# Products of a zero tile ahead of the first transposes, the layernorm's start put in another order, and two stages of products moved

**Profiler page.** One profiled execution on the slowest core, in us unless ns is written; L12 is line 12 of the kernel. 1 busy time (PEld: TensorE's weight loads), 2 busy tenths in 40 slices (PEclk: granted clock), 3 DMA queues, 4 the chain that ended last, 5 costly groups with the idle time before them and its releaser, 6 DMA issues.

```text
span 181.5 us, 3146 instructions; the slowest of 8 cores (175.4 to 181.5 us)
## 1 busy us (share of the span) xinstructions
PE 162.0 (89%) x1221; PEld 125.4 (69%) x1221; DVE 104.0 (57%) x194; ACT 77.3 (43%) x184; POOL 91.4 (50%) x73
## 2 busy tenths in 40 slices
PE   0199999999889999868999999997999999999980
PEld 0175678787765757544977958986687797998940
DVE  0856429326784779862791888645529786404220
ACT  2010660634684446222705669999022742222200
POOL 1593000000262298952652799979606499714740
PEclk9999999999999999996999999999789999999999
DMA  5899999999998204544280256996000000000003
GB/s 143 194 341 357 304 309 324 329 353 317 312 198 260 109 0 107 107 115 130 37 199 29 87 175 171 248 225 142 4 0 4 4 0 0 4 0 0 0 0 119
DMA packets 10387, 26.11 MB, mean 144 GB/s; under 512 B 1618, under 2 KB 4946, under 8 KB 9604
## 3 DMA queue, kind: packets, MB, share of 16 engines
q1 hardware_dynamic: 8756, 18.70, 35.5%
q0 software_dynamic: 1296, 6.85, 13.5%
q10 hardware_dynamic: 320, 0.36, 0.6%
HBM read 23.81 MB, written 2.10 MB: 143 GB/s over the span
## 4 chain that ended last, share of the span: by engine, by line
PE 69%; DMA 7%; DVE 5%; ACT 5%; SPq 4%; POOL 4%; issue 2%; POOLq 1%; ACTq 0%; DVEq 0%
PE ps L705 10%; PE ps L1270 6%; PE ps L1351 6%; DMA kb<-qk_dram 5%; PE ps L1299 4%; PE ps L769 4%; SPq L962 4%; PE ps L1330 3%; PE ps L1331 3%; POOL qk L975 3%; PE ps L1332 3%; PE ps L1289 3%; PE ps L807 3%; PE ps L819 2%; PE ps L784 2%; PE ps L1278 2%
## 5 line engine op out<-in xcount | busy, mean ns | idle before, releaser
L992 POOL TENSOR_TENSOR gu_lo<-gu,gu_hi 128x1024 fp32r<-128x1024 f32 x10 | 26.1, 2617 | 11.8 <-ACT gu_hi L1057 11.6
L352 POOL TENSOR_TENSOR prob<-prob,rsum 128x512 f32<-128x512 f32 x8 | 8.9, 1110 | 41.3 <-DVE rsum L594 41.2
L1330 PE MATMUL ps<-x_hi,gu_hi 128*128 128x256 f32 x80 | 25.2, 316 | 0.0
L1331 PE MATMUL ps<-x_lo,gu_hi 128*128 128x256 f32 x80 | 22.6, 283 | 0.0
L1332 PE MATMUL ps<-x_hi,gu_lo 128*128 128x256 f32 x80 | 22.5, 281 | 0.0
L705 PE MATMUL ps<-xT,w_conv 128*128 128x256 f32 x72 | 19.2, 427 | 0.2 <-ACT xT L431 0.2
L705 PEld LDWEIGHTS ps<-xT,w_conv 128*128 128x128 f32 x72 | 15.0, 213 | 4.7 <-issue 2.1
L1195 DVE SCALAR_TENSOR_TENSOR gs<-th,ps 128x256 f32<-128x256 f32 x11 | 4.7, 426 | 23.3 <-ACT th L1084 23.3
L1330 PEld LDWEIGHTS ps<-x_hi,gu_hi 128*128 128x128 f32 x80 | 15.2, 191 | 2.0 <-issue 1.7
L1331 PEld LDWEIGHTS ps<-x_lo,gu_hi 128*128 128x128 f32 x80 | 15.3, 191 | 1.6 <-issue 1.5
L407 ACT ACTIVATE prob<-ps,nmx 128x128 f32<-128x128 f32 x32 | 11.4, 368 | 11.5 <-DVE nmx L588 11.4
(11 more groups left out here) (152 smaller groups left out, 339.6 us busy)
## 6 DMA issues: line engine op xcount, KB each, us to landing
w<-w_in SPq DMA_DIRECT2D x3, 1024.0 KB, 12.0
w_rest<-w_rest_in SPq DMA_DIRECT2D x5, 512.0 KB, 20.5
w_conv<-w_conv_in SPq DMA_DIRECT2D x4, 576.0 KB, 11.9
qk_dram<-qk SPq DMA_DIRECT2D x8, 192.0 KB, 2.3
qb<-qk_dram SPq DMA_DIRECT2D x6, 256.0 KB, 5.3
kb<-qk_dram SPq DMA_DIRECT2D x6, 256.0 KB, 8.5
pk<-gu_packed_in SPq DMA_DIRECT2D x4, 352.0 KB, 11.8
w_rest<-w_rest_in SPq DMA_DIRECT2D x1, 1024.0 KB, 20.3
```

What stands on the lines that cost most here:

```text
L992: pool.tensor_tensor(gu_lo[:, :, 2 * m * P:2 * (m + 1) * P], v, gu_hi[:, (m - SPLIT) % N_HI, :, :].bitcast(F32), ALU.subtract).then_inc(s_ ...
L1330: pe.matmul(bank, high, x_hi[:, k, :], start=(k == 0), stop=False)
L1331: pe.matmul(bank, high, x_lo[:, k, :], start=False, stop=False)
```

**Old kernel.**

| what | value |
|---|---|
| time, median of 3 runs | 181.84 us (180.12 to 183.04) |
| the profiled execution | 183.28 us, span of its slowest core (core 7) 181.5 us |
| spans of the other cores | 175.4 to 178.1 us |
| mean granted TensorE clock | 0.979 on core 7, 0.990 to 1.000 on the others |
| busy share, core 7 | PE 89%, DVE 57%, POOL 50%, ACT 43% |
| first tile of x: issued, lands | 0.74 us, 3.1 us later |
| VectorE's index arithmetic, then first statistics | 4.08 to 5.42 us, then from 5.42 us |
| first rstd on GpSimd, normalised tile 0 | 7.41 us, 8.01 to 8.56 us |
| GpSimd clears kh | 3.97 us, from 10.34 us |
| granted clock in 78:80, 80:82, 82:84, 84:86 us, core 7 | 1.00, 0.95, 0.50, 0.70 |
| PE idle in 120:127 us, core 0, core 1, core 7's wait for kb | 1.21 us, 1.31 us, 1.11 us |

**Reference program.**

```python
x = x + _L0_attn_ref(xn, ...) + _L0_ffn_ref(xn, ...)   # xn = _layernorm(x)
# L0_attn: a convolution of 3 taps (512 -> 3 * 128), q, k, v of 16 heads of 64,
#   causal attention in blocks of 128, out projection, projection to 512
# L0_ffn: xn @ W_base.T, a router over 8 experts, LoRA products of rank 16
xn = _layernorm(x)
x = x + _L1_attn_ref(xn, ...) + _L1_ffn_ref(xn, ...)
# L1_attn: q, k, v (512 -> 512); per token a softmax over 32 x 32 head pairs
#   scores = einsum('bshd,bstd->bsht', q, k); context = probs @ v
# L1_ffn: w = scales[g_idx] * (nibble - (zero[g_idx] + 1));
#   h = silu(x @ w_gate) * (x @ w_up); h @ w_d        (512 -> 2 x 1376 -> 512)
```

**Modification.** TensorE multiplies a zero tile ten times once the first tile of x has landed, and once more after the transposes of tile 0 and of tile 2. GpSimd clears the zero tile and kh at the start, ahead of the reciprocal roots and the index gathers. VectorE takes the statistics of x first and places the steps of the index arithmetic between them; the choice of scales (transpose, copy) moves from ahead of the transposes to after the second step of the convolution, and the groups of scales each one step later. At the end of layer 0 TensorE multiplies the bf16 identity by itself 10, 6 and 10 times ahead of products that wait for ScalarE, and `added(1)` moves behind the transposes of layer 1's first tile. In layer 1 the down products go ahead of the scores.

```diff
@@ -162,6 +162,7 @@
         ("probT", [P, 2, HG * P], F32), ("qh", [P, NPAIR, L], F32), ("vh", [P, NBLK, H0 * DH0], F32), ("a", [P, L], F32),
         ("har", [P, NT, AR], F32), ("hT", [P, L], F32), ("brow", [P, D], F32)))
     o, brow2, neg = at.row(at.stage + KEYS_AT + 6 * GU_COLS, (("o", [P, NPAIR, L], F32), ("brow2", [P, D], F32), ("neg", [P, HG * P], BF16)))
+    blank = at("blank", [P, D], BF16, at.stage + KEYS_AT + 6 * GU_COLS)
     tab, = at.row(at.stage + 4 * (KD * LC + 3 * L + 2 * NPAIR * L), (("tab", [P, GU_COLS // 2], F32),))
     near, chosen = at.row(at.stage + 4 * (KD * LC + 3 * L + 2 * NPAIR * L + 3 * HG * P + 2 * HG * P + NPAIR * L), (
         ("near", [P, KD, P // KD], F32), ("chosen", [P, P], F32)))
@@ -200,7 +201,7 @@
     res_in, packed_in = sem("res_in"), [sem(f"packed_in{k}") for k in range(KD)]
     gu_in = [sem(f"gu_in{k}") for k in range(KD)]
     tab_in, choice_chain, group_full, group_out = (sem(n) for n in "tab_in choice_chain group_full group_out".split())
-    zeroed, kh_zeroed, mhalf_set, brow_ready = sem("zeroed"), sem("kh_zeroed"), sem("mhalf_set"), sem("brow_ready")
+    blank_set, zeroed, kh_zeroed, mhalf_set, brow_ready = sem("blank_set"), sem("zeroed"), sem("kh_zeroed"), sem("mhalf_set"), sem("brow_ready")
     index_chain, index_ready, gu_nib, gu_z_turned, gu_z_split, gu_sum = (
         sem(n) for n in "index_chain index_ready gu_nib gu_z_turned gu_z_split gu_sum".split())
     gu_made, base_read = keep["gu_made"], sem("base_read")
@@ -217,16 +218,18 @@
     res_ready, base_full, x1_ready, st1_done = sem("res_ready"), keep["base_full"], sem("x1_ready"), keep["st1_done"]
 
     N_CONST = 4
+    N_WARM, N_BRIDGE = 10, 1
 
     S_ROUTER = (0, 1, 2, 3, 4, 5)
     R_STEPS = 13
 
     S_BASE = (4, 6)
+    N_SHORT, N_LONG = 6, 10
     I_STEPS = 4
 
     SELECTED = 2
     GROUPS = ((0, 512), (512, 1024), (1024, GU_COLS // 2))
-    GROUP_AFTER = (1, 3, 5)
+    GROUP_AFTER, TURNED_AFTER = (2, 4, 6), 1
     S_GATHER = {1: 3}
     S_RESIDUAL = 4
     S_ADAPTERS = 7
@@ -329,21 +332,21 @@
             first, table = (GU_COLS, gu_zeros) if k < SELECTED else (0, gu_table)
             pool.indirect_dma_start(gu[:, k, first:GU_ROW], None, table, bass.IndirectOffsetOnAxis(idx[:, k:k + 1], 0)).then_inc(gu_in[k], 16)
 
+        pool.memset(blank[:], 0.0).then_inc(blank_set, 1)
         pool.memset(mv[:], 0.0).then_inc(zeroed, 1)
         pool.memset(mhalf[:], -0.5).then_inc(mhalf_set, 1)
         pool.memset(near[:], 0.0).then_inc(mhalf_set, 1)
+        for half in range(2):
+            pool.memset(kh[half * DH0:(half + 1) * DH0, :, 1 - half, :], 0.0).then_inc(kh_zeroed, 1)
+            pool.wait_ge(kh_zeroed, half + 1)
         pool.wait_ge(mhalf_set, 2)
-        pool.wait_ge(index_ready, 1)
-        gather(0)
         for n, c in enumerate((slice(0, 1), slice(1, NTC))):
             pool.wait_ge(ve_ready, n + 1)
             pool.tensor_tensor(rstd[:, c], veps[:, c], mhalf[:, c], ALU.pow).then_inc(rstd_ready, 1)
-        for k in range(1, SELECTED):
+        pool.wait_ge(index_ready, 1)
+        for k in range(SELECTED):
             gather(k)
         pool.wait_ge(xn_ready, NTC)
-        for half in range(2):
-            pool.memset(kh[half * DH0:(half + 1) * DH0, :, 1 - half, :], 0.0).then_inc(kh_zeroed, 1)
-            pool.wait_ge(kh_zeroed, half + 1)
         pool.wait_ge(conv_in[1], 16)
         gather(SELECTED)
         for s in range(STEPS):
@@ -420,8 +423,6 @@
         act.dma_start(xin[0:P, 1, :], x[P:2 * P, :]).then_inc(x_in[1], 16)
         for r in range(KD):
             act.dma_start(tab[P // KD * r:P // KD * r + G_GU, :], gu_table[:, r % 2 * GU_COLS // 2:(r % 2 + 1) * GU_COLS // 2]).then_inc(tab_in, 16)
-        act.wait_ge(choice_chain, 2)
-        act.activation(chosen[:], ps[:, XT, 0:P], ACT.Copy).then_inc(choice_chain, 1)
         def projected(t):
             act.wait_ge(wo_done, t + 1)
             act.activation(a[:, t * P:(t + 1) * P], ps[:, mm_bank("wo"), t * P:(t + 1) * P], ACT.Identity, bias=bias(B_O)).then_inc(a_ready, 1)
@@ -429,6 +430,8 @@
         for k in range(0, KD, 2):
             act.wait_ge(xt_done, k + 1)
             act.activation(xT[:, k, :], ps[:, XT + k, 0:LC], ACT.Copy).then_inc(xT_act, 1)
+        act.wait_ge(choice_chain, 2)
+        act.activation(chosen[:], ps[:, BASE + 1, 0:P], ACT.Copy).then_inc(choice_chain, 1)
         for n in range(len(GROUPS)):
             spread_out(n)
         act.wait_ge(const_in, 16 * N_CONST)
@@ -481,12 +484,17 @@
 
             dve.wait_ge(zeroed, 1)
             stats_of(0)
+            index_read()
+            moments_of(0)
+            index_below()
+            guarded(0, 1, 1)
             stats_of(1)
-            moments_of(0)
-            guarded(0, 1, 1)
+            index_wrapped()
             stats_of(2)
             moments_of(1)
+            index_bounded()
             moments_of(2)
+            index_made()
             guarded(1, NTC, 2)
             for t in range(NTC):
                 v = xin[0:tile_rows(t), t, :]
@@ -501,22 +509,30 @@
                 e = dve.tensor_scalar(near[:, 2 * k:2 * k + 2, 0:G_GU], groups, gf[:, k:k + 1], None, ALU.is_equal)
             e.then_inc(choice_chain, 1)
 
-        def indices():
-
-            def step(n, ins):
-                ins.then_inc(index_chain, 1)
-                dve.wait_ge(index_chain, n)
-
+        index_parts = ((slice(0, KD), G_GU), (slice(KD, KD + FT), G_D))
+
+        def index_read():
             dve.wait_ge(index_loaded, 16)
-            step(1, dve.tensor_copy(gf[:], gi))
-            parts = ((slice(0, KD), G_GU), (slice(KD, KD + FT), G_D))
-            for c, g in parts:
+            dve.tensor_copy(gf[:], gi).then_inc(index_chain, 1)
+
+        def index_below():
+            dve.wait_ge(index_chain, 1)
+            for c, g in index_parts:
                 e = dve.tensor_scalar(gn[:, c], gf[:, c], 0.0, float(g), ALU.is_lt, ALU.mult)
-            step(2, e)
-            step(3, dve.tensor_tensor(gf[:], gf[:], gn[:], ALU.add))
-            for c, g in parts:
+            e.then_inc(index_chain, 1)
+
+        def index_wrapped():
+            dve.wait_ge(index_chain, 2)
+            dve.tensor_tensor(gf[:], gf[:], gn[:], ALU.add).then_inc(index_chain, 1)
+
+        def index_bounded():
+            dve.wait_ge(index_chain, 3)
+            for c, g in index_parts:
                 e = dve.tensor_scalar(gf[:, c], gf[:, c], 0.0, float(g - 1), ALU.max, ALU.min)
-            step(I_STEPS, e)
+            e.then_inc(index_chain, 1)
+
+        def index_made():
+            dve.wait_ge(index_chain, I_STEPS)
             dve.tensor_copy(idx[:], gf[:]).then_inc(index_ready, 1)
 
         def odd_keys(hg):
@@ -615,12 +631,12 @@
 
         keep["tile_steps"] = (tile_sum, tile_moments)
 
-        indices()
-        choose()
         norm()
         for k in range(1, KD, 2):
             dve.wait_ge(xt_done, k + 1)
             dve.tensor_copy(xT[:, k, :], ps[:, XT + k, 0:LC]).then_inc(xT_dve, 1)
+        choose()
+
         def prepared(k):
             gu_nibbles(dve, k)
             gu_turned(dve, k)
@@ -669,7 +685,19 @@
                     gu_scaled(dve, SELECTED, half)
 
     def on_pe(pe):
+        def idle_products(n):
+            for _ in range(n):
+                pe.matmul(ps[:, MM, :], blank[:, 0:P], blank[:], start=True, stop=True)
+
+        def choice_turned():
+            pe.wait_ge(choice_chain, 1)
+            pe.transpose(ps[:, BASE + 1, 0:P], near[:].rearrange("p r g -> p (r g)"), idf[:]).then_inc(choice_chain, 1)
+
         def transposes_in():
+            pe.wait_ge(blank_set, 1)
+            pe.wait_ge(x_in[0], 16)
+            idle_products(N_WARM)
+            pe.wait_ge(ident_in, 16)
             for t in range(NTC):
                 pe.wait_ge(xn_ready, t + 1)
                 for k in range(KD):
@@ -677,6 +705,8 @@
                     last = pe.transpose(ps[:, XT + k, t * P:t * P + r], xin[0:r, t, k * P:(k + 1) * P], idf[0:r, 0:r])
                     if t == NTC - 1:
                         last.then_inc(xt_done, 1)
+                if t != 1:
+                    idle_products(N_BRIDGE)
 
         def scales_chosen(n):
             first, end = GROUPS[n]
@@ -684,6 +714,7 @@
                 own = slice(P // KD * r, P // KD * r + G_GU)
                 if n == 0:
                     pe.wait_ge(tab_in, 16 * KD)
+                    pe.wait_ge(choice_chain, 3)
                     pe.wait_ge(xT_act, r // 2 + 1)
                     pe.wait_ge(xT_dve, (r + 1) // 2)
                 else:
@@ -705,6 +736,8 @@
                         last = pe.matmul(ps[:, CONV[m], 0:L], w_conv[:, c + m * W:c + (m + 1) * W], xT[:, k, j:j + L], start=first, stop=end)
                         if end:
                             last.then_inc(conv_full, 1)
+                    if j * KD + k == TURNED_AFTER:
+                        choice_turned()
                     if j * KD + k in GROUP_AFTER:
```

(21 more changed lines are left out.)

**Estimate beforehand.** TensorE was taken to bound the kernel nearly throughout; three terms summed to 5.8 us, up to 8.3 us on core 7, counted as 6.5 us after GpSimd's and VectorE's chains take something back: 175.4 us, range 172.6 to 178.4 us.

**Outcome.** The changed kernel takes 194.31 us (median of four executions, 193.75 to 195.09) against 181.48 us for the kernel before, 7.1% more by these medians. The profiled execution took 193.75 us, with a span of 191.9 us on its slowest core.

What follows compares the result with a forecast made beforehand.

Steps and rivals of the forecast that it cites:

- The start: Before and in the first convolution products: full rate beforehand saves 2.7 us, convolution starts perhaps 1.3 us earlier; together about 3.8 us.
- the seam of the layers: Between layers 0 and 1: moved transposes hide in the wait for ScalarE; about 0.9 us everywhere, another 0.9 on core 7.
- the wait for the keys: Layer 1, before the scores: down product fills the 1.11 us wait for kb; about 1.1 us, up to 1.6 more on core 7.
- The sum: Whole kernel, start, seam and kb wait together: 5.8 us where the clock holds, up to 8.3 us on core 7.
- The strongest objection: Half rate lasts until about 17 us regardless, another core loses clock later: about 180 us, no change; chance within 2% 0.13.

**Why the prediction was wrong.**

**Main cause.** The ten products of the zero tile make TensorE's granted clock fall to 0.81 at 14 to 16 us on two to eight of the cores, for 159 to 162 us on the six fallen cores that were traced. With all products of the zero tile taken out of the changed kernel and nothing else, it took 176.02 us and no core of four executions fell; with them it takes 194.31 us and fallen cores were in all six. Ten such products added to the kernel before, and nothing else, made cores fall in three of five executions, which then took 195.80 to 198.17 us. With all that the change does after 70 us taken back and its start left as it is, cores fell in five of six executions (196.60 us). That the zero products are the cause is shown by these runs. How they act is shown less firmly. It is likely that the convolution has a part: brought to the full rate before it starts, it multiplies real data at full density from 10 us on. With four small zero products after each of its first nine products, at the same full rate, no pair of cores fell in six executions (177.46 us); this ran on another chip, where the changed kernel was not run.

The Trainium skill (TensorE: Matmul & The Clock Gate, the note on a peak-current limiter) states that once three cores of a die run dense products, the whole die is taken to 13/16 of the clock, 1.95 GHz, within about 5 to 20 us, and that all-zero operands don't trip this. The trace agrees on the value (0.81) and nearly on the onset, 4.4 us after the convolution's start on core 6. On the operands, zeros in the first nine products of the convolution went with 4 fallen pairs of 24 on one chip, against 16 of 24 in the changed kernel. By the same note of the Trainium skill dense products on three cores are enough, the whole die goes down together and the limit holds while the load lasts; here the kernel without zero products kept 1.00 on core 0 with TensorE busy for 147.14 of 150 us, cores 6 and 7 of the changed kernel fell while 4 and 5 stayed at 1.000, and the clock came back at 176 us with TensorE at work. The measurement decides in these three points.

**What the low clock costs.** The fallen cores took 191.8 and 191.9 us, those that kept the clock 171.5 us in the median: 20.3 us. If all of the 161 us at the low clock went by that clock, full clock would save 161 x 0.19 = 30 us of them. It costs less, since not all time goes by that clock: four down products took 2.27 us instead of 1.88, but the 128 small score products took 2.52 us at either clock, and part of the waits was absorbed (PE is idle 7.5 us of core 6's span, and 10.0 us of core 2's).

**The start: the convolution earlier and at full rate, said to be worth 3.8 us.** The prediction was that ten products of zeros bring TensorE to its full rate before the convolution (2.7 us) and that the convolution starts earlier (1.3 us); these two add up to 4.0, not 3.8. At the convolution it was nearly so. Averaged over the eight cores it started at 10.69 us instead of 11.76 (1.1 us, said 1.3), and its first twelve instructions took 2.86 us instead of 4.98 (2.1 us, said 2.7). The 2.7 was core 7's own 5.48 against 2.79; the other cores needed 4.29 to 5.49 us. Together 3.2 us. At the end of the span less was left. Cores with a mean clock of 0.996 or more had a median span of 176.25 us before, and of 173.9 us (five cores) with the start as changed and the later parts taken back: about 2.4 us. One place where it was lost is core 0 of the changed kernel, which waits 1.0 and 1.2 us for weights of layer 0 that had not landed, where core 0 before waits for none. The zero products' share is about 2.2 us: without them the convolution still started at 10.92 us, and the median span was 173.4 us against 171.2 over all executions. So about 2 us were what they had to win, against 20 us to lose.

**The later parts: the seam of the layers, said 0.9 us, and the wait for the keys, said 1.1 us, with 0.9 and 1.6 us more where the clock had halved.** The prediction was that the last addition of layer 0, moved behind the transposes of layer 1, would hide these in a wait for ScalarE, and that a down product would fill the scores' wait for their keys (kb). The mechanism was right. On core 2 the stretch from the last addition to the projections went from 1.91 us (81.84 to 83.75) to 0.96 us, and its wait of 0.89 us for kb is gone. The half clock around both is gone too: the mean clock on cores that don't fall is 0.997 to 1.000, where cores before had down to 0.978. Among cores with a mean clock of 0.996 or more the later parts took the median from 173.9 to 171.2 us, 2.7 us instead of 2.0. Over all cores that kept their clock at the start they took it from 175.6 to 171.2 us. That they don't cost clock is shown by the 176.02 us of the kernel without zero products.

**The sum, 5.8 us where the clock holds and 8.3 us on core 7.** The median span went from 177.5 to 171.5 us on the cores that kept their clock: 6.0 us. That this lies near 5.8 us is in part luck. Among cores at full clock before and after it is 176.25 to 171.2 us, about 5 us, made of a start worth 1.4 us less than said and later parts worth 0.7 us more; the rest of the 6.0 us goes with the half clock that many cores had before and lack now, and which the prediction counted on core 7 alone.

**The step that failed: that the zero products raise the rate of the convolution at no cost to the clock.** The sum took 2.7 us for it, under the words "where the clock holds", and nothing against it. The strongest objection that the prediction named had another core losing clock later, but at 180 us, which is no loss against the time before, and the chance of slower was put at 0.01. There was no term for a fall that the zero products bring on and that lasts some 160 us; the runs showed 20 us for it on each fallen core. No row before showed such a fall, but the slow first convolution products, at the low rate for 4 to 5 us on every core, were read as pure waste of 2.7 us. Where they stood no clock fell to 0.81: in none of 16 pairs of the changed kernel without zero products and in none of the 72 pairs of the kernel before.

**What stays open.** Whether and why the step to dense work counts. A limit that reacts to a step from little to full real work, rather than to the level, would fit: in the kernels without zero products, where dense real work comes behind slow products, no core fell, nor did any with real products at half density behind the zero products. No run tests this by itself, and in one execution of the kernel before with ten zero products the convolution ran at full rate from 10.65 us on without a fall. Why zeros for the first nine products still let cores 6 and 7 fall in four of six executions; the moment of those falls was not recorded. Why ten products alone, in the kernel before, made fewer pairs fall (6 of 20) than in the changed kernel (16 of 24) was not isolated: there waits of 0.28 to 0.86 us still stand between the zero products, the transposes and the convolution.

**What to carry to other kernels.**

On eight cores, warming TensorE up with products of zeros ahead of its first dense stage can cost more than the warm-up wins: here about 2 us per core won, 20 us on the slowest lost. Judge such a change by the granted clock of every core in every execution, not by the timeline of one core: six of the eight cores of the profiled execution got faster. Filling small gaps in mid-kernel with useful products (a down product ahead of scores that wait for a transfer, transposes ahead of an addition) was safe here and also saved the half clock that followed the gaps: with those parts and no zero products the kernel is 3.3% faster than before.

**What the runs showed of the hardware that was not expected.**

- The low clock of 0.81 came in pairs of neighbouring cores, on one to four of the four pairs of an execution. On the six fallen cores that were traced (two of the changed kernel, four of the kernel with its later parts taken back) it began at 14.5 to 15.5 us and lasted 159 to 162 us: to 176 us on core 6 after, with the full clock for the rest of the kernel although PE was busy 11.50 of the last 14 us.
- It seems to depend on the data: 16 of 24 pairs with real operands from the start of the convolution, 4 of 24 with zeros in its first nine products at the same timing, 0 of 24 with real ones thinned by zero products. The first count was not taken beside the other two.
- A wait of 1.21 us for a transfer, followed by 128 score products of 32 columns, was followed by some 3 us at half clock (0.50 in 124:126 us, 0.70 in 126:128), which turned a down stage of 1.88 us into one of 3.36 us; with the down product moved into the wait this did not happen on the cores looked at.
- The granted clock reads 1.00 over the start of every core, yet without zero products the convolution's first twelve instructions took 4.27 to 5.38 us and later ones 2.86: for the first microseconds the durations tell the rate and the clock column doesn't.
- Small products of 32 columns took 2.52 us per 128 at clocks of 1.00 and 0.81 alike.
